# Expert stage of a token, attention and mixture-of-experts block: four elementwise steps of part one made for two units at a time, rings of six

## Chip, cores and metric

The kernel runs on one core of one Trainium2 chip. The metric is the device time of one execution in microseconds (us), as the median of several runs. Engines: TensorE (PE, with its weight loads PEld), VectorE (DVE), ScalarE (ACT), GpSimd (POOL) and SyncE (SP), which here issues all DMAs.

## What is computed

16 images are cut into patches and embedded (37 tokens of 192 each, 592 tokens in all), go through causal attention with 12 heads and a layer norm, and then through a mixture of 8 experts of which each token takes 2. All data is float32. The part that the change touches is the mixture:

```
logits = h @ Wr + br
topk_vals, topk_idx = top_k(logits, 2);  router_scores = softmax(topk_vals)
gu = min(h @ Wgu + bgu, 7.0)                 # all 8 experts: gate and up, 192 columns each
gate, up = gu[..., :192], maximum(gu[..., 192:], -7.0)
activated = (up + 1) * gate * sigmoid(1.702 * gate)
down = activated @ Wd + bd
output = sum over the 2 chosen experts of down * router_score
h = layernorm(h + output)
```

## The kernel before

Each engine has its own program, written out by hand; the order inside an engine is fixed, and semaphores with constant counts tie the engines. TensorE multiplies float32 operands as sums of products of rounded high and low parts, so every activation and weight exists as a `_hi` and a `_lo` tile.

The expert stage works on **units**. The tokens are cut into part one (256 tokens, units 0 to 11) and part two (336 tokens, units 12 to 23); the 8 x 192 inner columns are cut into FT = 12 tiles of 128 rows. A unit is one part and one such tile, held as 128 x 256 or 128 x 336 elements. For each unit there are these steps:

- TensorE, `gate_up` (line 1202): ten matmuls, five into a gate bank and five into an up bank; each kind has two banks, used in turn.
- ScalarE, `gating` (line 601): silu of the gate bank into the ring `silu`.
- VectorE, `ups` (line 887): the up bank into the ring `up`.
- Part one only: TensorE, `spreads` (line 1225), the routing weight of each token spread over the unit's rows, and ScalarE's copy of it to the ring `spread` (line 629). In part two the spread comes by DMA from SP (line 356).
- VectorE, `weighted` (line 901): glu = silu x spread, the routing product. Then `hidden` (line 914): hid = up x glu.
- ScalarE, `hidden_hi` (line 615): the rounded high part of hid. GpSimd, `hidden_lo` (line 449): hid minus it (unit 23's is on VectorE, line 923).
- TensorE, `down` (line 1248, with the bias matmuls of line 1244 ahead of a part's first unit): adds hid_hi and hid_lo times the down weights into banks that stay open over the whole part. It waits first for the unit's count of `hid_lo_done`.

All four compute engines run the loop `for u in range(LAST_STEP)`, and `due(u, step)` tells which units of a kind fall to step u. gate and up of unit u belong to step u, a spread to step u+3, glu, hid, hid_hi and hid_lo to step u+4 (a little sooner from unit 10 on: units 10 and 11 both fall to step 14), down to step u+7, later u+6 and less: units 0 to 4 in steps 7 to 11, units 5 and 6 in step 12, 7 in step 13, 8 and 9 in step 14, 10 in step 15, 11 in step 16. Within a step TensorE's list is: gate and up, a spread, downs. VectorE's is: glu and hid of the units due, then `ups`, then the routing of part two, which is `choose` in pieces (lines 827 to 851) in steps 7 to 9 and `share_out` (lines 863, 868) in step 9. TensorE turns that routing (`routes`, line 1210) at the end of step 10. ScalarE's list is: silu, spread copy, hid_hi, and single pieces such as the two halves of part two's h1 (step 3) and the shares (step 8). GpSimd has only hid_lo here.

The rings `up`, `silu`, `glu`, `hid`, `hid_hi`, `hid_lo` have seven slots, unit u in slot u % 7; `spread` has 7 + 5, and SP loads part two's first five tiles into the additional slots and waits with the rest until all products of part one are made. A writer waits until the slot's former user is done: for hid_hi and hid_lo this is the down product of unit u - 7.

Of the kernel before, what the change touches and what calls it, by code (L numbers as in the profile page):

```python
# [22 lines left out]
F32 = mybir.dt.float32  # L23
# [3 lines left out]
ALU = mybir.AluOpType  # L27
ACT = mybir.ActivationFunctionType
# [20 lines left out]
FT = EXPERTS * INNER // P  # L49
# [15 lines left out]
ALPHA, LIMIT, EPS = 1.702, 7.0, 1e-5  # L65
SILU_LIMIT = ALPHA * LIMIT / (1.0 + math.exp(-ALPHA * LIMIT))
# [15 lines left out]
def part_range(part):  # L82

    a, b = PARTS[part]
    return a * P, min(b * P, TOKENS) - a * P


def build_program(nc, x_t, w_emb, small, w_qk, w_v, w_o, sel, w_experts, out):
    with ExitStack() as ctx:
# [3 lines left out]
        def sem(name):  # L93
            return ctx.enter_context(nc.semaphore(name))
# [55 lines left out]
        with ExitStack() as att:  # L150
# [21 lines left out]
            prob_sum = sb(att, "prob_sum", [PAIR_TOKENS, 2, HEADS])  # L172
            prob_inv = sb(att, "prob_inv", [PAIR_TOKENS, 2, HEADS])
        NMAX = part_range(1)[1]
        SPREAD_MORE = 5
        route_w = sb(ctx, "route_w", [EXPERTS, NMAX])
        route_dram = nc.dram_tensor("route_dram", (EXPERTS, NMAX), F32, kind="Internal").ap()
        GU_RING, RING = 7, 7
        up = sb(ctx, "up", [P, GU_RING, NMAX])
        silu = sb(ctx, "silu", [P, RING, NMAX])  # L180
        spread = sb(ctx, "spread", [P, RING + SPREAD_MORE, NMAX])
        glu = sb(ctx, "glu", [P, RING, NMAX])
        hid = sb(ctx, "hid", [P, RING, NMAX])
        hid_hi = sb(ctx, "hid_hi", [P, RING, NMAX], F32R)
        hid_lo = sb(ctx, "hid_lo", [P, RING, NMAX], F32R)
# [43 lines left out]
        spread_done, up_done, silu_done, bg_done = (  # L229
            sem(n) for n in ("spread_done", "up_done", "silu_done", "bg_done"))  # L230
        glu_done, hid_done, hid_lo_last = sem("glu_done"), sem("hid_done"), sem("hid_lo_last")
        half_gap_done = sem("half_gap_done")
        hid_hi_done, hid_lo_done, down_ps = sem("hid_hi_done"), sem("hid_lo_done"), sem("down_ps")
# [8 lines left out]
        units = [(part, t) for part in range(2) for t in range(FT)]  # L242
        UNITS = len(units)
# [10 lines left out]
        def due(u, step):  # L254

            lag, first, sooner = step

            def upto(v):
                return min(UNITS, v + 1 - lag + sum(v >= c for c in sooner)) if v >= first else 0
            return range(upto(u - 1), upto(u))  # L260

        LO_ON_DVE = 1
        LAST_STEP = UNITS + DOWN[0] - len(DOWN[2])
# [2 lines left out]
        def tiles_down(u):  # L266

            return sum(PARTS[part][1] - PARTS[part][0] for part, _ in units[:u + 1])
# [26 lines left out]
        def spread_slot(u):  # L295

            part, t = units[u]
            if part == 0:
                return u % RING
            return RING + t if t < SPREAD_MORE else t - SPREAD_MORE  # L300

# [29 lines left out]
        def _(sp):  # L331
# [20 lines left out]
            for t in range(FT):  # L352
                if t == SPREAD_MORE:
                    sp.wait_ge(glu_done, FT)
# [19 lines left out]
        def _(pool):  # L374
# [68 lines left out]
            def hidden_lo(u):  # L443
# [3 lines left out]
                if u >= RING:  # L447
                    pool.wait_ge(down_ps, tiles_down(u - RING))
                pool.tensor_tensor(hid_lo[:, r, 0:n], hid[:, r, 0:n], hid_hi[:, r, 0:n].bitcast(F32),  # L449
                                   ALU.subtract).then_inc(hid_lo_done, 1)  # L450

            for u in range(LAST_STEP):
                for v in due(u, LO):
                    if v < UNITS - LO_ON_DVE:
                        hidden_lo(v)


# [1 line left out]
        def _(act):  # L459
# [149 lines left out]
            def hidden_hi(u):  # L609
                n = part_range(units[u][0])[1]  # L610
                r = u % RING
                act.wait_ge(hid_done, u + 1)
                if u >= RING:
                    act.wait_ge(down_ps, tiles_down(u - RING))
                act.activation(hid_hi[:, r, 0:n], hid[:, r, 0:n], ACT.Copy).then_inc(hid_hi_done, 1)  # L615

            for u in range(LAST_STEP):
                if 1 < u < UNITS:
                    gating(u)
                if u == 2:  # L620
                    route_rounded(0)
                for v in due(u, SPREAD):
                    if v >= FT:
                        continue
                    n = part_range(units[v][0])[1]
                    act.wait_ge(spread_ps, v + 1)
                    if v >= RING:
                        act.wait_ge(glu_done, v - RING + 1)
                    act.activation(spread[:, v % RING, 0:n], bank[spread_bank(v)][:, 0:n], ACT.Copy,  # L629
                                   scale=1.0 / ALPHA)\  # L630
                        .then_inc(spread_done, 1)
                for v in due(u, HIDDEN):
                    hidden_hi(v)
                if u == 10:
                    route_rounded(1)
                if u == FIRST_PART_DOWN + 3:
                    act.wait_ge(mv2_done, 2)
                    act.activation(std[:, 0:2], mv[:, 0:2, 1], ACT.Sqrt, bias=eps[:]).then_inc(std2_done, 1)
                if u == 3:
                    h1_rounded(1)  # L640
                if u == 8:
                    shares(1)
# [10 lines left out]
        def _(dve):  # L653
# [251 lines left out]
            def hidden(u):  # L905
# [5 lines left out]
                if u >= RING:  # L911
# [2 lines left out]
                dve.scalar_tensor_tensor(out=hid[:, r, 0:n], in0=up[:, u % GU_RING, 0:n], scalar=1.0 - LIMIT,  # L914
                                         in1=glu[:, r, 0:n], op0=ALU.max, op1=ALU.mult).then_inc(hid_done, 1)

            def hidden_lo(u):
                n = part_range(units[u][0])[1]
                r = u % RING
                dve.wait_ge(hid_hi_done, u + 1)  # L920
                if u >= RING:
                    dve.wait_ge(down_ps, tiles_down(u - RING))
                dve.tensor_tensor(hid_lo[:, r, 0:n], hid[:, r, 0:n], hid_hi[:, r, 0:n].bitcast(F32),
                                  ALU.subtract).then_inc(hid_lo_last, 1)
# [49 lines left out]
            choose(0, [3, 4])  # L974
            for u in range(LAST_STEP):
                for v in due(u, HIDDEN):
                    if v < UNITS - 1:
                        weighted(v)
                    hidden(v)
                if u == UNITS - 1:  # L980
                    weighted(u)
                if 0 < u < UNITS:
                    ups(u)
                if u == 0:
                    share_out(0)
                if u == 2:
                    route_rests(0)
                if u == 4:
                    h1_rests(1)
                if u in (7, 8, 9):  # L990
                    choose(1, [(0, 2, 4)[u - 7]])
                for v in due(u, LO):
                    if v >= UNITS - LO_ON_DVE:
                        hidden_lo(v)
                if u in (7, 8):
                    choose(1, [(1, 3)[u - 7]])
                if u == 9:
                    share_out(1)
                if u == 11:
                    route_rests(1)  # L1000

                if u == FIRST_PART_DOWN:
                    sum_h1(0)
                    sum_h1(1)
                if u == FIRST_PART_DOWN + 2:
                    sum_stats(0, 1)
                if u == FIRST_PART_DOWN + 5:
                    results(0, (0, 1))
# [403 lines left out]
```

## Time and profile before

| | |
|---|---|
| runs | 120.80, 120.85, 120.99 us |
| median | 120.85 us |
| profiled execution, its own time | 120.78 us |
| its span, first to last instruction | 119.0 us |
| around the span | 1.78 us |
| granted TensorE clock, mean | 0.990 of 2.4 GHz |
| busy: TensorE, its loads | 110.0, 104.5 us |
| busy: VectorE, ScalarE, GpSimd | 96.9, 71.3, 67.8 us |

The profile shows one execution. Times in it are us from the start of the span. A busy time is the sum of the engine's instructions; matmuls overlap in the pipeline, so their durations add up to more than the time they take. A row of the timeline gives the start, the duration, the engine, the line of the kernel, the tiles with their shapes, and in brackets how long the engine was idle before and who released it. An instruction of VectorE or ScalarE can be listed as beginning before the former has ended, as the tail of one lies over the head of the next. The expert loop's step 2 begins at about 59.4 us with line 1202, and the last matmul ends at about 113.5 us.

### The profile page before, as it was taken

To read this page: it belongs to the slowest core of one execution; us is meant where nothing else is said; L and a number is where in the kernel's file an instruction comes from. 1 tells how busy PE (TensorE), PEld (TensorE's weight loads), DVE (VectorE), ACT (ScalarE), POOL (GpSimd) and SP (SyncE) were. 2 spreads that over 40 slices of the span, in tenths; PEclk is the share of its full clock that TensorE was granted. 3 is DMA by queue.
4 is the path that set the end of the run, shared out by engine and by line. 5 is a ranking of instruction groups with operands and counts; after the bars stand their busy time and mean duration, and the time that the engine had idled before them with its cause. 6 is when DMAs were issued, how large, how long until landed. Compare 5 with 4: busy or idle time off the path is not lost.

```text
span 119.0 us, 2668 instructions
## 1 busy us (share of the span) xinstructions
PE 110.0 (92%) x943; PEld 104.5 (88%) x943; DVE 96.9 (81%) x243; ACT 71.3 (60%) x159; POOL 67.8 (57%) x70
## 2 busy tenths in 40 slices
PE   6879988999999999999999999999999999999930
PEld 2469888989999998999999999999999999999920
DVE  6659998979997778378869999996699999897760
ACT  4396476844667675794979566664454349814540
POOL 8899955992999997755052343423445543353300
PEclk9999999999999999999999999999999999999995
DMA  3999970007144554100000000015275200001002
GB/s 77 353 399 418 402 269 6 0 3 199 44 123 128 143 157 141 49 0 6 0 3 0 0 8 0 0 47 164 88 136 198 71 0 8 3 0 66 0 0 87
DMA packets 6061, 11.28 MB, mean 95 GB/s; under 512 B 712, under 2 KB 3232, under 8 KB 6048
## 3 DMA queue, kind: packets, MB, share of 16 engines
q1 hardware_dynamic: 6048, 11.12, 28.7%
q8 instruction: 7, 0.11, 0.4%
q14 instruction: 6, 0.05, 0.1%
HBM read 10.65 MB, written 0.47 MB: 93 GB/s over the span
## 4 chain that ended last, share of the span: by engine, by line
PE 73%; DVE 13%; issue 4%; DMA 3%; ACT 3%; SPq 1%; DVEq 0%
PE bank L1202 26%; PE bank L1248 15%; PE bank L1117 7%; PE bank L1101 5%; PE bank L1064 4%; PE bank L1142 4%; DVE x_lo L669 3%; DMA we_raw<-w_emb 3%; PE bank L1128 2%; PE bank L1096 2%; PE bank L1152 1%; PE bank L1225 1%; PE bank L1164 1%; DVE h_alo L708 1%; ACT we_sb L507 1%
## 5 line engine op out<-in xcount | busy, mean ns | idle before, releaser
L449 POOL TENSOR_TENSOR hid_lo<-hid,hid_hi 128x256 fp32r<-128x256 f32 (+1 forms) x23 | 20.5, 895 | 28.8 <-ACT hid_hi L615 27.8
L419 POOL TENSOR_TENSOR experts_lo<-stage,experts_hi 128x704 fp32r<-128x704 f32 x12 | 20.1, 1681 | 7.2 <-ACT experts_hi L531 7.2
L601 ACT ACTIVATE silu<-bank,bg_scaled 128x256 f32<-128x256 f32 (+1 forms) x24 | 12.0, 502 | 10.2 <-PE bank L1202 10.0
L914 DVE SCALAR_TENSOR_TENSOR hid<-up,glu 128x256 f32<-128x256 f32 (+1 forms) x24 | 16.7, 695 | 0.9
L1248 PE MATMUL bank<-experts_hi,hid_lo 128*128 128x192 f32 (+1 forms) x60 | 16.2, 270 | 0.0
L1248 PE MATMUL bank<-experts_lo,hid_hi 128*128 128x192 f32 (+1 forms) x60 | 16.2, 269 | 0.0
L615 ACT ACTIVATE hid_hi<-hid 128x256 fp32r<-128x256 f32 (+1 forms) x24 | 10.7, 448 | 9.2 <-DVE hid L914 8.2
L1248 PE MATMUL bank<-experts_hi,hid_hi 128*128 128x192 f32 (+1 forms) x60 | 16.1, 268 | 0.0
L1202 PE MATMUL bank<-h_ahi,experts_hi 128*128 128x256 f32 (+1 forms) x48 | 15.0, 313 | 0.0
L887 DVE TENSOR_SCALAR up<-bank,bu 128x256 f32<-128x256 f32 (+1 forms) x24 | 12.5, 520 | 3.0 <-PE bank L1202 2.9
L1202 PE MATMUL bank<-h_bst,experts_lo 128*128 128x256 f32 (+1 forms) x48 | 14.3, 298 | 0.0
L1202 PE MATMUL bank<-h_bst,experts_hi 128*128 128x256 f32 (+1 forms) x48 | 14.3, 297 | 0.0
L1202 PE MATMUL bank<-h_ahi,experts_lo 128*128 128x256 f32 (+1 forms) x48 | 14.3, 297 | 0.0
L1202 PE MATMUL bank<-h_alo,experts_hi 128*128 128x256 f32 (+1 forms) x48 | 14.2, 297 | 0.0
L901 DVE SCALAR_TENSOR_TENSOR glu<-silu,spread 128x256 f32<-128x256 f32 (+1 forms) x24 | 12.7, 530 | 1.5 <-ACT spread L629 1.2
L1248 PEld LDWEIGHTS bank<-experts_hi,hid_hi 128*128 128x128 f32 (+1 forms) x60 | 11.0, 183 | 0.0
L1248 PEld LDWEIGHTS bank<-experts_lo,hid_hi 128*128 128x128 f32 (+1 forms) x60 | 11.0, 183 | 0.0
L1248 PEld LDWEIGHTS bank<-experts_hi,hid_lo 128*128 128x128 f32 (+1 forms) x60 | 10.9, 182 | 0.0
L431 POOL TENSOR_TENSOR probs<-expd,prob_inv 74x444 f32<-74x444 f32 x8 | 7.4, 930 | 3.5 <-DVE prob_inv L765 3.5
L531 ACT ACTIVATE experts_hi<-stage 128x704 fp32r<-128x704 f32 x12 | 9.2, 778 | 0.0
L1202 PEld LDWEIGHTS bank<-h_ahi,experts_hi 128*128 128x128 f32 x48 | 9.1, 189 | 0.1
L1202 PEld LDWEIGHTS bank<-h_ahi,experts_lo 128*128 128x128 f32 x48 | 9.1, 189 | 0.0
(168 smaller groups left out, 317.0 us busy)
## 6 DMA issues: line engine op xcount, KB each, us to landing
stage<-w_experts SPq DMA_DIRECT2D x12, 352.0 KB, 3.1
x_raw<-x_t SPq DMA_DIRECT2D x6, 296.0 KB, 4.9
spread<-route_dram SPq DMA_DIRECT2D x8, 168.0 KB, 3.7
sel_raw<-sel SPq DMA_DIRECT2D x1, 768.0 KB, 7.7
spread<-route_dram SPq DMA_DIRECT2D x8, 84.0 KB, 3.6
we_raw<-w_emb SPq DMA_DIRECT2D x1, 480.0 KB, 3.9
wqk_raw<-w_qk SPq DMA_DIRECT2D x1, 384.0 KB, 6.1
out<-result SPq DMA_DIRECT2D x2, 192.0 KB, 2.0
```

The costliest lines, as they stand in the source:

```text
L419: pool.tensor_tensor(experts_lo[:, lot, cols], stage[:, k % STAGES, :], experts_hi[:, lot, cols].bitcast(F32), ALU.subtract).then_inc(spli ...
L431: pool.tensor_tensor(probs[:, p % 2, :].rearrange("q (h k) -> q h k", h=HEADS), expd[:, p % 2, :].rearrange("q (h k) -> q h k", h=HEADS), ...
L449: pool.tensor_tensor(hid_lo[:, r, 0:n], hid[:, r, 0:n], hid_hi[:, r, 0:n].bitcast(F32), ALU.subtract).then_inc(hid_lo_done, 1)
L531: act.activation(experts_hi[:, lot, cols], stage[:, k % STAGES, :], ACT.Copy).then_inc(split_hi, 1)
L601: act.activation(silu[:, u % RING, 0:n], bank[GATE_BANK[u % 2]][:, 0:n], ACT.Silu, bias=bg_scaled[:, t:t + 1], scale=ALPHA).then_inc(silu_ ...
L615: act.activation(hid_hi[:, r, 0:n], hid[:, r, 0:n], ACT.Copy).then_inc(hid_hi_done, 1)
L887: dve.tensor_scalar(up[:, u % GU_RING, 0:n], bank[UP_BANK[u % 2]][:, 0:n], bu1[:, t:t + 1], LIMIT + 1.0, ALU.add, ALU.min).then_inc(up_don ...
L901: dve.scalar_tensor_tensor(out=glu[:, r, 0:n], in0=silu[:, r, 0:n], scalar=SILU_LIMIT, in1=spread[:, spread_slot(u), 0:n], op0=ALU.min, op ...
L914: dve.scalar_tensor_tensor(out=hid[:, r, 0:n], in0=up[:, u % GU_RING, 0:n], scalar=1.0 - LIMIT, in1=glu[:, r, 0:n], op0=ALU.max, op1=ALU.m ...
L1117: mm = pe.matmul(bank[VALUES_BANK[p % 2]][0:KEYS, m * D:(m + 1) * D], h[:, m * PAIRS + p].rearrange("d v k -> d (v k)"), wt[:, r, :], star ...
L1202: mm = pe.matmul(ps, wt[:, lot, w], h[:, t0:t0 + n], start=(k == 0), stop=(k == 4))
L1248: mm = pe.matmul(acc(i), h[:, u % RING, cols], wt[:, t // TL, down_weights(t)], start=False, stop=(t == FT - 1 and k == 2), skip_group_che ...
```

## The change

For the units of part one (below TOGETHER = 12), `weighted`, `hidden`, `hidden_hi` and `hidden_lo` are made for two units in one instruction each. `both(v)` is true for the odd units: when an odd unit v falls due, the instruction for v-1 and v is issued on a tile of 2 x 256 elements (two neighbouring slots), waits for the inputs of both, and raises its semaphore by two. When an even unit falls due nothing is issued. Units 12 to 23 are made one by one as before. TensorE's program, `gating`, `ups` and the spread copies are not edited, and `down` waits for the same counts. The rings have six slots (so a pair never wraps around), `spread` has 6 + 6.

```diff
--- before.py
+++ after.py
@@ -172,10 +172,10 @@
             prob_sum = sb(att, "prob_sum", [PAIR_TOKENS, 2, HEADS])
             prob_inv = sb(att, "prob_inv", [PAIR_TOKENS, 2, HEADS])
         NMAX = part_range(1)[1]
-        SPREAD_MORE = 5
+        SPREAD_MORE = 6
         route_w = sb(ctx, "route_w", [EXPERTS, NMAX])
         route_dram = nc.dram_tensor("route_dram", (EXPERTS, NMAX), F32, kind="Internal").ap()
-        GU_RING, RING = 7, 7
+        GU_RING, RING = 6, 6
         up = sb(ctx, "up", [P, GU_RING, NMAX])
         silu = sb(ctx, "silu", [P, RING, NMAX])
         spread = sb(ctx, "spread", [P, RING + SPREAD_MORE, NMAX])
@@ -259,6 +259,12 @@
                 return min(UNITS, v + 1 - lag + sum(v >= c for c in sooner)) if v >= first else 0
             return range(upto(u - 1), upto(u))
 
+        TOGETHER = FT
+
+        def both(v):
+
+            return v < TOGETHER and v % 2 == 1
+
         LO_ON_DVE = 1
         LAST_STEP = UNITS + DOWN[0] - len(DOWN[2])
         FIRST_PART_DOWN = next(u for u in range(LAST_STEP) if FT - 1 in due(u, DOWN))
@@ -449,9 +455,20 @@
                 pool.tensor_tensor(hid_lo[:, r, 0:n], hid[:, r, 0:n], hid_hi[:, r, 0:n].bitcast(F32),
                                    ALU.subtract).then_inc(hid_lo_done, 1)
 
+            def hidden_lo_two(u):
+                n = part_range(units[u][0])[1]
+                r = u % RING
+                pool.wait_ge(hid_hi_done, u + 2)
+                if u >= RING:
+                    pool.wait_ge(down_ps, tiles_down(u + 1 - RING))
+                pool.tensor_tensor(hid_lo[:, r:r + 2, 0:n], hid[:, r:r + 2, 0:n],
+                                   hid_hi[:, r:r + 2, 0:n].bitcast(F32), ALU.subtract).then_inc(hid_lo_done, 2)
+
             for u in range(LAST_STEP):
                 for v in due(u, LO):
-                    if v < UNITS - LO_ON_DVE:
+                    if both(v):
+                        hidden_lo_two(v - 1)
+                    if TOGETHER <= v < UNITS - LO_ON_DVE:
                         hidden_lo(v)
 
 
@@ -614,6 +631,14 @@
                     act.wait_ge(down_ps, tiles_down(u - RING))
                 act.activation(hid_hi[:, r, 0:n], hid[:, r, 0:n], ACT.Copy).then_inc(hid_hi_done, 1)
 
+            def hidden_hi_two(u):
+                n = part_range(units[u][0])[1]
+                r = u % RING
+                act.wait_ge(hid_done, u + 2)
+                if u >= RING:
+                    act.wait_ge(down_ps, tiles_down(u + 1 - RING))
+                act.activation(hid_hi[:, r:r + 2, 0:n], hid[:, r:r + 2, 0:n], ACT.Copy).then_inc(hid_hi_done, 2)
+
             for u in range(LAST_STEP):
                 if 1 < u < UNITS:
                     gating(u)
@@ -630,7 +655,10 @@
                                    scale=1.0 / ALPHA)\
                         .then_inc(spread_done, 1)
                 for v in due(u, HIDDEN):
-                    hidden_hi(v)
+                    if both(v):
+                        hidden_hi_two(v - 1)
+                    if v >= TOGETHER:
+                        hidden_hi(v)
                 if u == 10:
                     route_rounded(1)
                 if u == FIRST_PART_DOWN + 3:
@@ -914,6 +942,30 @@
                 dve.scalar_tensor_tensor(out=hid[:, r, 0:n], in0=up[:, u % GU_RING, 0:n], scalar=1.0 - LIMIT,
                                          in1=glu[:, r, 0:n], op0=ALU.max, op1=ALU.mult).then_inc(hid_done, 1)
 
+            def weighted_two(u):
+
+                n = part_range(units[u][0])[1]
+                r, s = u % RING, spread_slot(u)
+                dve.wait_ge(silu_done, u + 2)
+                dve.wait_ge(spread_done, u + 2)
+                if u >= RING:
+                    dve.wait_ge(hid_done, u - RING + 2)
+                dve.scalar_tensor_tensor(out=glu[:, r:r + 2, 0:n], in0=silu[:, r:r + 2, 0:n], scalar=SILU_LIMIT,
+                                         in1=spread[:, s:s + 2, 0:n], op0=ALU.min, op1=ALU.mult)\
+                    .then_inc(glu_done, 2)
+
+            def hidden_two(u):
+
+                n = part_range(units[u][0])[1]
+                r = u % RING
+                dve.wait_ge(glu_done, u + 2)
+                dve.wait_ge(up_done, u + 2)
+                if u >= RING:
+                    dve.wait_ge(hid_hi_done, u - RING + 2)
+                    dve.wait_ge(hid_lo_done, u - RING + 2)
+                dve.scalar_tensor_tensor(out=hid[:, r:r + 2, 0:n], in0=up[:, r:r + 2, 0:n], scalar=1.0 - LIMIT,
+                                         in1=glu[:, r:r + 2, 0:n], op0=ALU.max, op1=ALU.mult).then_inc(hid_done, 2)
+
             def hidden_lo(u):
                 n = part_range(units[u][0])[1]
                 r = u % RING
@@ -974,6 +1026,11 @@
             choose(0, [3, 4])
             for u in range(LAST_STEP):
                 for v in due(u, HIDDEN):
+                    if both(v):
+                        weighted_two(v - 1)
+                        hidden_two(v - 1)
+                    if v < TOGETHER:
+                        continue
                     if v < UNITS - 1:
                         weighted(v)
                     hidden(v)
```

## Rows read from the trace of the kernel before

**Rows 1.** Page: its first line, and busy time, share and instructions of TensorE.

```profile
span 119.0 us, 2668 instructions
...
PE 110.0 (92%) x943; PEld 104.5 (88%) x943; DVE 96.9 (81%) x243; ACT 71.3 (60%) x159; POOL 67.8 (57%) x70
```

**Rows 2.** Waits of TensorE's matmuls: us in total, times, longest; first and last of six.

```profile
PE bank L1020 <- DVE zeros_bf L654: 1.2, 1, 1.2
...
PE bank L1142 <- ACT ctx_t L575: 0.3, 1, 0.3
```

**Rows 3.** Windows: length, busy us (instructions) by engine, clock, DMA share, GB/s.

```profile
89.40:113.50 24.10, 24.10 (x195) 24.07 (x194) 21.03 (x39) 12.92 (x23) 10.65 (x11) 1.00 0.13 41
```

**Rows 4.** Timeline, single instructions: start us, us, engine, line, output<-inputs, shapes.

```profile
54.61 1.67 POOL L419 TENSOR_TENSOR experts_lo<-stage,experts_hi 128x704 fp32r<-128x704 f32 x1 [1.18 <-ACT experts_hi L531]
...
86.93 0.50 DVE L901 SCALAR_TENSOR_TENSOR glu<-silu,spread 128x336 f32<-128x336 f32 x1
...
88.43 0.49 ACT L615 ACTIVATE hid_hi<-hid 128x336 fp32r<-128x336 f32 x1 [1.01 <-DVE hid L914]
...
96.69 0.91 POOL L449 TENSOR_TENSOR hid_lo<-hid,hid_hi 128x336 fp32r<-128x336 f32 x1 [0.96 <-PE bank L1248]
```

**Rows 5.** Timeline of step 14 and 15: units 10 and 11.

```profile
84.74 0.38 ACT L629 ACTIVATE spread<-bank 128x256 f32<-128x256 f32 x1 [0.35 <-PE bank L1225]
...
85.21 0.43 DVE L901 SCALAR_TENSOR_TENSOR glu<-silu,spread 128x256 f32<-128x256 f32 x1 [1.01 <-ACT spread L629]
...
85.51 0.74 POOL L449 TENSOR_TENSOR hid_lo<-hid,hid_hi 128x256 fp32r<-128x256 f32 x1 [1.58 <-ACT hid_hi L615]
...
85.67 0.86 DVE L914 SCALAR_TENSOR_TENSOR hid<-up,glu 128x256 f32<-128x256 f32 x1
...
86.56 0.42 ACT L615 ACTIVATE hid_hi<-hid 128x256 fp32r<-128x256 f32 x1 [1.13 <-DVE hid L914]
...
87.06 0.96 POOL L449 TENSOR_TENSOR hid_lo<-hid,hid_hi 128x256 fp32r<-128x256 f32 x1 [0.81 <-ACT hid_hi L615]
...
87.41 0.25 PE L1248 MATMUL bank<-experts_hi,hid_hi 128*128 128x192 f32 x1
```

**Rows 6.** Timeline of steps 13 and 14: units 9 and 8.

```profile
82.70 0.41 ACT L615 ACTIVATE hid_hi<-hid 128x256 fp32r<-128x256 f32 x1
...
84.54 0.25 PE L1248 MATMUL bank<-experts_hi,hid_hi 128*128 128x192 f32 x1
```

**Rows 7.** Timeline of steps 4 to 7: unit 4's up, unit 1's product, unit 0's down.

```profile
63.65 0.48 DVE L887 TENSOR_SCALAR up<-bank,bu 128x256 f32<-128x256 f32 x1
...
65.20 0.43 DVE L901 SCALAR_TENSOR_TENSOR glu<-silu,spread 128x256 f32<-128x256 f32 x1
...
68.33 0.25 PE L1244 MATMUL bank<-bd_hi,route_st 128*128 128x192 f32 x1
```

**Rows 8.** Timeline of the routing beside steps 8 to 10.

```profile
57.52 0.14 DVE L843 TENSOR_TENSOR gap<-top 128x2 f32<-128x2 f32 x1
...
70.51 0.28 PE L1202 MATMUL bank<-h_bst,experts_lo 128*128 128x256 f32 x1
...
71.21 0.48 DVE L887 TENSOR_SCALAR up<-bank,bu 128x256 f32<-128x256 f32 x1
...
72.02 0.56 DVE L843 TENSOR_TENSOR gap<-top 128x3 f32<-128x3 f32 x1
...
72.70 0.42 DVE L901 SCALAR_TENSOR_TENSOR glu<-silu,spread 128x256 f32<-128x256 f32 x1
...
74.20 0.85 DVE L863 TENSOR_TENSOR pick<-pick,share 128x24 f32<-128x24 f32 x2
...
75.08 0.18 DVE L868 TENSOR_TENSOR route<-pick 128x24 f32<-128x24 f32 x1
...
75.32 0.49 PE L1210 MATMUL bank<-sm,route 128*8 128x128 f32 x3
```

**Rows 9.** Windows, TensorE alone: length, busy us (instructions), clock, DMA share, GB/s.

```profile
6.00:8.00 2.00, 1.23 (x9) 1.00 1.02 396
```

## The prediction, made before the change was run

> **What bounds the kernel now.** I read four views in this order. First the page: TensorE is busy for 110.0 of the 119.0 us [rows 1]. A busy TensorE need not be what sets the end, so next the waits of TensorE: six kinds are listed, and every one belongs to the embedding, the queries, the values or the projection; no line of the expert stage (1202, 1225, 1244, 1248) has ever waited [rows 2]. Then the windows: of the 24.10 us up to the last matmul it is busy 24.10 [rows 3]. So from step 2 of the expert loop to the last matmul the time is the length of TensorE's own list. The other engines have idle time that costs nothing, and work taken off them gives nothing. What can change the time is a moment at which TensorE arrives at a unit whose parts are not ready: each such lateness goes whole into the end, as no later gap can take it back. So the question is how much room each unit has.
>
> **Operations of two units: their length.** The change replaces, for units 0 to 11, twelve operations of each kind by six on 2x256 elements. No row shows one. From 256 to 336 elements VectorE's product goes from 0.43 to 0.50 us, ScalarE's hid_hi from 0.42 to 0.49, GpSimd's hid_lo from 0.74 to 0.91 [rows 4, 5]. The slope of 256 more elements adds 0.25, 0.22 and 0.54 us; GpSimd's operation of 704 elements took 1.67 us [rows 4], which gives 0.53. So I take 0.68 on VectorE, 0.64 on ScalarE, 1.27 on GpSimd. Each is bounded below by the length for one unit and above by twice that. I take the slope and not an end, because three sizes on GpSimd lie on one line. Saved are about 12 x 0.18 us of VectorE, 6 x 0.20 of ScalarE, 6 x 0.21 of GpSimd: 4.6 us in all, none of it on the path, so 0 from it.
>
> "Perfetto Trace Analysis" of the Trainium skill (section "Optimizing Scalar/DVE Operations") says that larger operations help throughput if the engine is saturated, as each has a fixed access cost (about 60 ns for VectorE on SBUF, an estimate of 0.7 us for the twelve saved). The trace shows the fixed part, and shows too that no one waits for that engine's throughput, so by the rule the sum would gain nothing either.
>
> **Where the even unit is held back.** Unit v of an even number is made when v+1 is due: one step later for units 0 to 8; units 10 and 11 fall due in the same step (14), so nothing moves there, but unit 10 must now wait for its neighbour's input. TensorE takes units 0, 2, 4, 6, 8, 10 in steps 7, 9, 11, 12, 14, 15, and the count it waits for now comes only with the pair. All times below are on the clock of the run before; each lateness is against the start of TensorE's matmul in it. From the end of a hid to its hid_hi pass 0.03 us, from hid_hi to hid_lo 0.08 [rows 5], from the last operation of the routing to its transposes 0.06 [rows 8].
>
> *Units 10 and 11.* The routing spread of unit 11 is copied from its bank at 84.74 and unit 11's product starts at 85.21; unit 10's had been made before, its hid_lo ran from 85.51 and TensorE began its down product at 87.41 [rows 5]. Now both products start at 85.21. hid starts 0.46 [rows 5] + 0.25 later, 85.92, ends 86.60; hid_hi 86.63 to 87.27; hid_lo 87.35 to 88.62; TensorE at 88.68. Late by **1.27 us**. With the bounds for all four operations: 0.02 (each as short as for one unit) to 2.0.
>
> *Units 8 and 9.* ScalarE's hid_hi stands in its list behind the copy of spread 10 and started at 82.70; TensorE's down product of unit 8 at 84.54 [rows 6]. 82.70 + 0.64 + 0.08 + 1.27 + 0.06 = 84.75: 0.21 late. This one is not added: spread 11 stands ahead of it in TensorE's list, so the chain of units 10 and 11 runs on beside this stall and the 1.27 above contains it.
>
> *Units 0 and 1.* Unit 1's product started at 65.20 after the parts of part two's h1 on VectorE [rows 7]. In step 4 line 887 no longer stands behind unit 0's two operations (it began at 63.65 [rows 7]) and only waits for its matmul; I estimate that the list comes 0.1 earlier, 65.10. Then 65.81 hid, 66.49 its end, hid_hi to 67.16, hid_lo 67.24 to 68.51, TensorE 68.57 against 68.33 [rows 7]: **0.24 late** (0 to 0.9 by the bounds).
>
> *Units 2 and 4* have a whole step of some 2 us more and come in time. *Unit 6* is made in step 11 and taken as the second of step 12; with the same lengths its hid_lo ends, by my estimate, half a microsecond ahead of its turn. 0 for the three.
>
> *What stands behind the new waits.* ScalarE's hid_hi of a pair waits for both hids, and the next silu and the next spread copy stand behind it: in step 14 the next silu begins after 87.27, a few tenths later than now, and its bank is wanted again only two steps on; in step 5 the spread copy of unit 3 gets 0.6 later, to about 67.8, and the product of units 2 and 3 with it, a unit pair with 2 us of room. GpSimd has nothing else in its list. VectorE's product of two waits for the later spread, and behind it stands line 887, whose bank is wanted again two steps on. 0 for these.
>
> **A longer hold of the shared port.** VectorE operations with two SBUF inputs stand while GpSimd works: hid beside a hid_lo took 0.86 us, not 0.43, and ended as that one's 0.74 us had passed [rows 5]. Who is behind such an operation matters: the route of part two. Its lines 863 (two operations, 0.85 us) and 868 end at 75.26 and TensorE's transposes of it start at 75.32, directly on it [rows 8]: no room at all. The walk after the change: unit 8's up is evacuated when its matmul ends, 70.51 + 0.28 and a hop of 0.04 (estimate, by the hops above), 70.83 and not 71.21; line 843 starts 0.81 later, 71.64, and with GpSimd idle then takes 0.14 as for part one; 0.12 on [rows 8] the product of units 4 and 5 starts, 71.90; its hid is 72.61 to 73.29; hid_hi to 73.96; hid_lo 74.04 to 75.31. Line 863 comes 1.50 us after the product in the run before [rows 8], now 2.00, so 73.90; 868 cannot start before GpSimd has the port, and waits until 75.31. It ends at 75.46 if it alone is held, at 75.65 if the second of 863 is. Against 75.26: I take **0.25 us** late (0 to 0.4; nothing if the route slips in ahead). The page "SBUF — State Buffer" of the Trainium skill (section "SBUF: two separate sides") calls the shared port pair an exclusive lock for the whole instruction. By a sharing of bandwidth instead, this term would be near 0 and the sum 1.5; the rows just read agree with the lock.
>
> **Rings of six.** hid_hi and hid_lo of unit u now wait for the down product of unit u-6. The closest to look at is unit 16: its hid_lo was at 96.69 [rows 4], unit 10's down product at 87.41 [rows 5] and now 1.3 later. Eight us of room: 0. VectorE's and ScalarE's waits on each other point to a unit that stands five or more steps back in the same lists: 0. SP issues six spreads of part two ahead of its wait, not five, and units 12 to 17 thus lie ready earlier, while unit 18 is first used in step 20: 0. If that cover were gone, it would show as a wait of VectorE's product in part two, on which TensorE is two steps from depending.
>
> **The sum.** 1.27 + 0.24 + 0.25 = 1.76 us of TensorE waits, none of which is given back. On the profiled execution: span 119.0 + 1.76 = 120.8, with the 1.78 us around it (120.78 - 119.0) 122.54. That run is 0.07 below the median 120.85, so 122.6 for the median.
>
> **The rivals.**
> - *No stall (120.8, not slower).* The four operations for two units cost together about what those for one do, 2.0 us in place of 3.3. Then units 10 and 11 are ready at 87.43 against 87.41. It decides from the point where the chain of four is under 2.0 us. Against it: the slopes of [rows 4, 5]. A gain over that is not to be had, as TensorE's list is unchanged. 0.05.
> - *Only part of it (121.1 to 121.6).* The doubles come near 0.55, 0.5 and 1.05 us, and the route and unit 0 are in time: 0.7 late at unit 10, 121.5. 0.06.
> - *A drop of TensorE's clock.* After a stall of 1.3 us TensorE would run at 1.2 GHz and not 2.4. Part two's 24.10 us [rows 3] hold eleven steps of 2.2; one of them at half speed is 2.2 more, 124.8. Against it: TensorE stood still for 0.8 of 2 us between 6 and 8 us, and the granted clock stayed at 1.00, the upper level [rows 9]. "TensorE: Matmul & The Clock Gate" of the Trainium skill (section "What's actually happening") has such a fall after idle time; these rows hold none for stalls of this size. 0.04.
> - *More stalls (123.4 to 124).* The doubles are nearer twice the single ones, so that unit 10 is 2.0 late, the route 0.4 and unit 0 0.6. 0.07.
>
> **How the numbers follow.** The forecast, stalls of 0.9 to 2.6 us, gets the remaining 0.76; 0.02 are for a gain by something not named. The range: at its lower end the chain of unit 10 is 0.4 shorter and the other terms half, 121.6; at its upper end 2.6 us, 123.5. Chances, with 0.2% (0.24 us) as about what a measurement of this kernel can tell from none: faster 0.02, within it 0.05 (no stall), slower 0.93 (all others).
>
> **What would show it.** In the profile after: TensorE waits at line 1248 for GpSimd's hid_lo once near 1.1 us (step 15) and once near 0.2 (step 14); a wait at line 1244 in step 7; one at line 1210 for line 868. The two-unit operations of 2x256 at 0.68, 0.64 and 1.27 us; all else of TensorE's list as long as before, part two only shifted; no wait at a ring. Wrong would be: no wait at 1248, a double hid_lo under 1.0 us, or a clock under 1.00.

## The result and the profile after

| | before | after |
|---|---|---|
| median | 120.92 us (4 runs) | 123.45 us (4 runs, 123.12 to 123.62) |
| ratio | | 1.0202, 95% interval 1.0181 to 1.0222 |
| profiled execution | 120.78 us | 123.62 us |
| its span | 119.0 us | 121.8 us |
| VectorE, ScalarE, GpSimd busy | 96.9, 71.3, 67.8 us | 93.4, 70.9, 64.7 us |

The changed kernel is slower by 2.5 us. Its lines stand lower in the file: 1259 is gate and up (1202 before), 1282 the spreads (1225), 1301 and 1305 the down products (1244, 1248), 1267 the transposes of the routing (1210), 953 and 966 the two-unit glu and hid, 640 hid_hi, 464 hid_lo, 929, 942, 632 and 455 the same for one unit, 654 the spread's copy (629), 915 `ups` (887), 891 and 896 the last steps of the routing (863, 868). In the versions tried below a line can stand a few lines away.

The page: its first line, the busy times, and the granted clock of TensorE in 40 slices of the span (9 is 90% of 2.4 GHz or more):

```profile
span 121.8 us, 2638 instructions
...
PE 111.5 (92%) x943; PEld 104.7 (86%) x943; DVE 93.4 (77%) x231; ACT 70.9 (58%) x153; POOL 64.7 (53%) x64
...
PEclk9999999999999999999999999999999999999997
```

The other engines lost 7.0 us of work between them (5.7 of it inside the expert stage, where 4.6 were reckoned) and the kernel gained none of it, as [rows 1, 3] had it. What the run before had no line for is in the waits of TensorE's matmuls (us in total, times, longest), at three lines of the expert stage:

```profile
PE bank L1305 <- POOL hid_lo L464: 1.0, 1, 1.0
...
PE bank L1301 <- POOL hid_lo L464: 0.3, 1, 0.3
...
PE bank L1267 <- DVE route L896: 0.2, 1, 0.2
```

To see their full price, and not the idle part alone, read the starts of TensorE's matmuls around them in the timeline:

```profile
68.43 0.28 PE L1282 MATMUL bank<-route_st,sel_sb 128*128 128x256 f32 x1
...
68.99 0.36 PE L1301 MATMUL bank<-bd_hi,route_st 128*128 128x192 f32 x1 [0.28 <-POOL hid_lo L464]
...
69.19 0.27 PE L1301 MATMUL bank<-bd_lo,route_st 128*128 128x192 f32 x1
...
75.94 0.27 PE L1305 MATMUL bank<-experts_lo,hid_hi 128*128 128x192 f32 x1
...
76.44 0.49 PE L1267 MATMUL bank<-sm,route 128*8 128x128 f32 x3 [0.23 <-DVE route L896]
...
85.59 0.28 PE L1282 MATMUL bank<-route_st,sel_sb 128*128 128x256 f32 x1
...
85.96 0.35 PE L1305 MATMUL bank<-experts_hi,hid_hi 128*128 128x192 f32 x1
...
88.79 0.32 PE L1259 MATMUL bank<-h_bst,experts_lo 128*128 128x336 f32 x1
...
90.14 0.35 PE L1305 MATMUL bank<-experts_hi,hid_hi 128*128 128x192 f32 x1 [1.02 <-POOL hid_lo L464]
...
90.33 0.28 PE L1305 MATMUL bank<-experts_hi,hid_lo 128*128 128x192 f32 x1
```

The steps from start to start that were 0.11, 0.14, 0.12 and 0.15 us in the kernel before are now 0.56, 0.50, 0.37 and 1.35: 0.45, 0.36, 0.25 and 1.20 more. After each wait for a down product the second matmul starts 0.19 or 0.20 us after the first, not 0.09: another 0.1 each, three times. I call this 0.1 the refilling; what TensorE does in it no run shows. Unit 0 thus costs 0.56, the routing 0.36, unit 8 0.36, unit 10 1.30: **2.58 us**.

Is that all? A length inside one profile tells it without what varies ahead of the expert stage: from VectorE's first `up` to its first statistics of the last tiles. Timeline of the kernel before, then of the changed one:

```profile
57.62 0.49 DVE L887 TENSOR_SCALAR up<-bank,bu 128x256 f32<-128x256 f32 x1
...
113.53 0.37 DVE L942 BATCH_NORM_STATS2 stats<-bank 128x6 f32<-128x192 f32 x1 [0.67 <-PE bank L1248]
```

```profile
57.83 0.49 DVE L915 TENSOR_SCALAR up<-bank,bu 128x256 f32<-128x256 f32 x1
...
116.35 0.37 DVE L994 BATCH_NORM_STATS2 stats<-bank 128x6 f32<-128x192 f32 x1 [0.67 <-PE bank L1305]
```

55.91 us before and 58.52 after, 2.61 more. I call it the stage length below; it is read from one execution of each kernel. The 0.21 us by which the stage began later here are not the change's: the program ahead of it is the same in all kernels, and its start lies between 57.50 and 58.15 us.

The group of the two-unit hid_lo (count, busy time, mean ns of one, idle before); the other three stand in the timelines of the next section:

```profile
L464 POOL TENSOR_TENSOR hid_lo<-hid,hid_hi 128x512 fp32r<-128x512 f32 x6 | 7.7, 1288 | 19.9 <-ACT hid_hi L640 17.0 <-issue 2.9
```

glu and hid are 0.69 us, hid_hi 0.63, hid_lo 1.29: the lengths foretold (0.68, 0.64, 1.27), against [rows 4, 5] for one unit.

### The profile page after: what moved, and what is told of

Same layout as the page of the kernel before. It is cut to its first block and busy times, and to the rows that moved or that the text cites. A ratio compares the mean times of both kernels' runs of the same rounds, so it can differ in the third digit from the quotient of the medians.

```text
span 121.8 us, 2638 instructions
## 1 busy us (share of the span) xinstructions
PE 111.5 (92%) x943; PEld 104.7 (86%) x943; DVE 93.4 (77%) x231; ACT 70.9 (58%) x153; POOL 64.7 (53%) x64
## 5 line engine op out<-in xcount | busy, mean ns | idle before, releaser
L464 POOL TENSOR_TENSOR hid_lo<-hid,hid_hi 128x512 fp32r<-128x512 f32 x6 | 7.7, 1288 | 19.9 <-ACT hid_hi L640 17.0
L455 POOL TENSOR_TENSOR hid_lo<-hid,hid_hi 128x336 fp32r<-128x336 f32 x11 | 10.8, 991 | 13.4 <-ACT hid_hi L632 13.4
L942 DVE SCALAR_TENSOR_TENSOR hid<-up,glu 128x336 f32<-128x336 f32 x12 | 9.0, 751 | 0.5
L1259 PEld LDWEIGHTS bank<-h_alo,experts_hi 128*128 128x128 f32 x48 | 9.0, 188 | 0.0
```

Of the source, the lines that this page charges most:

```text
L464: pool.tensor_tensor(hid_lo[:, r:r + 2, 0:n], hid[:, r:r + 2, 0:n], hid_hi[:, r:r + 2, 0:n].bitcast(F32), ALU.subtract).then_inc(hid_lo_do ...
L1259: mm = pe.matmul(ps, wt[:, lot, w], h[:, t0:t0 + n], start=(k == 0), stop=(k == 4))
```

## Why the terms came out larger: two chains

Timeline of the chain of units 10 and 11, to be read against [rows 5]:

```profile
85.91 0.39 ACT L654 ACTIVATE spread<-bank 128x256 f32<-128x256 f32 x1 [0.34 <-PE bank L1282]
...
86.49 0.69 DVE L953 SCALAR_TENSOR_TENSOR glu<-silu,spread 128x512 f32<-128x512 f32 x1 [2.46 <-ACT spread L654]
...
87.27 0.69 DVE L966 SCALAR_TENSOR_TENSOR hid<-up,glu 128x512 f32<-128x512 f32 x1
...
88.05 0.63 ACT L640 ACTIVATE hid_hi<-hid 128x512 fp32r<-128x512 f32 x1 [1.76 <-DVE hid L966]
...
88.81 1.27 POOL L464 TENSOR_TENSOR hid_lo<-hid,hid_hi 128x512 fp32r<-128x512 f32 x1 [2.91 <-issue]
```

and of units 0 and 1, against [rows 7]:

```profile
65.31 0.69 DVE L953 SCALAR_TENSOR_TENSOR glu<-silu,spread 128x512 f32<-128x512 f32 x1
...
66.09 0.69 DVE L966 SCALAR_TENSOR_TENSOR hid<-up,glu 128x512 f32<-128x512 f32 x1
...
66.88 0.63 ACT L640 ACTIVATE hid_hi<-hid 128x512 fp32r<-128x512 f32 x1 [1.34 <-DVE hid L966]
...
67.65 1.29 POOL L464 TENSOR_TENSOR hid_lo<-hid,hid_hi 128x512 fp32r<-128x512 f32 x1 [5.24 <-ACT hid_hi L640]
```

From the spread's copy to TensorE pass 4.23 us (85.91 to 90.14); I had reckoned 3.94. The operations are as long as I took them. The hops between them are not: copy to product 0.58 from start to start (0.47 before), end of the product to hid 0.09 (0.03), hid to hid_hi 0.09 (0.03), hid_hi to hid_lo 0.13 (0.08). That is 0.28 of the 0.29. The last hop, to TensorE, is 0.06 as before. So the longer hops are those into an operation of two units, whoever releases it, and not those out of one. (In the run dve below hid is made for two units and raises by two, hid_hi for one, and the hop between them is 0.03 to 0.04.) In the chain of units 0 and 1 the product starts just where I put it (65.10 plus the 0.21 of the later stage), and TensorE comes 3.68 us after it and not 3.47. The chain of waits shows an entry of its own between the end of that hid and its hid_hi, on the queue of ScalarE (start, us, what), and then the operation:

```profile
66.82 0.02 ACTq L637
...
66.88 0.64 ACT hid_hi L640
```

## The experiments

The theory: the change costs only where TensorE arrives at a unit or at the routing before it is ready. The rivals: the smaller rings hold somebody up; each pair costs by itself, wherever it stands (2.5 us by six is 0.42); VectorE's share alone does it; part two suffers. The kernel before, run beside them, had a median of 120.92 us for the changed kernel, 121.08 for rings to t8, 120.86 for later to inc1 and 121.03 for the last two. The ratio is not the quotient of two medians, and the two differ by up to 0.3%.

| kernel | median, us | ratio (95%) | stage length, above 55.91 |
|---|---|---|---|
| changed | 123.45 | 1.0202 (1.0181 to 1.0222) | 2.61 |
| rings | 121.00 | 1.0020 (0.9986 to 1.0053) | 0.06 |
| roomy | 121.43 | 1.0034 (1.0003 to 1.0065) | 0.43 |
| t10 | 122.61 | 1.0132 (1.0088 to 1.0175) | 1.41 |
| t8 | 122.08 | 1.0095 (1.0068 to 1.0122) | 0.93 |
| later | 122.67 | 1.0152 (1.0093 to 1.0210) | 1.66 |
| lo45 | 123.23 | 1.0183 (1.0142 to 1.0223) | 2.21 |
| dve | 122.25 | 1.0102 (1.0063 to 1.0140) | 1.32 |
| inc1 | 122.88 | 1.0152 (1.0110 to 1.0194) | 1.97 |
| route11 | 123.31 | 1.0177 (1.0152 to 1.0202) | 2.18 |
| later_route11 | 121.21 | 1.0012 (0.9984 to 1.0041) | 0.22 |

All diffs are against the changed kernel.

**rings.** The rings of six and no pairs.

```diff
-        TOGETHER = FT
+        TOGETHER = 0
```

> Rings of six (and SP's six early spreads) with every unit made alone, so none of the two-unit operations. Theory (TensorE loses only where a pair makes an even unit late): 120.9 us, no wait of TensorE at lines 1248/1244/1210's successors. Rival (the smaller rings hold somebody up): 121.3 us or more, up to the whole 123.4.

No difference that the interval can tell from none, and the stage is 0.06 us longer. So the rings, and SP's six early spreads, are by the stage length not more than 0.06 of the 2.61. That rival is out.

**t10 and t8.** The last pair, then the last two, taken back.

```diff
-        TOGETHER = FT
+        TOGETHER = 10    # t8: 8
```

> All pairs but the last: units 10 and 11 alone, as before the change. Theory: the wait ahead of unit 10's down product goes (TensorE's starts moved there from 1.3 to 2.6 us behind the kernel before), the one ahead of unit 8's of about 0.4 stays: 0.45 + 0.40 + 0.4 = 1.25 above before, 122.2 us. Rival (same cost for each pair): 123.0 us.

> Pairs for units 0 to 7 alone. Theory: only the wait ahead of unit 0's down product (0.5) and that for the routing of part two (0.4) are left: 121.8 us. Rival (same cost for each pair): 122.6 us.

The last pair alone is worth 1.20 us of stage length, the fifth 0.48: no equal price for each. t8 keeps unit 0's wait and the routing's, 0.56 + 0.36 = 0.92 by the starts in the changed kernel, and has 0.93. t10 was to lie at 1.25 and is at 1.41, since unit 8's wait did not stay as it was. Timeline of t10:

```profile
84.74 0.42 DVE L942 SCALAR_TENSOR_TENSOR hid<-up,glu 128x256 f32<-128x256 f32 x1
...
84.84 1.46 POOL L464 TENSOR_TENSOR hid_lo<-hid,hid_hi 128x512 fp32r<-128x512 f32 x1 [4.01 <-PE bank L1305]
...
86.36 0.36 PE L1305 MATMUL bank<-experts_hi,hid_hi 128*128 128x192 f32 x1 [0.26 <-POOL hid_lo L464]
```

Unit 10's product and hid, single again and ready early, run where the pair 8 and 9 wants its hid_lo, which takes 1.46 us and not 1.29. The step to unit 8's down product is 0.54 us and not 0.37. The one who waits for the port can be GpSimd too.

**roomy.** Pairs only for units 2 and 3, 6 and 7, which I had given room.

```diff
-            return v < TOGETHER and v % 2 == 1
+            return v in (3, 7)
```

(and the conditions for the single operations likewise, for all units but these four)

> Rings of six, and pairs only for units 2+3 and 6+7, whose down products come late enough. Theory: the two-unit operations cost nothing where the pair has room, 120.9 us, TensorE waits for neither. Rival (each pair costs about the same, 2.5 / 6 = 0.42 us): 121.75 us.

A miss for the theory as I had put it, though not for equal prices either: 0.43 above before and not 0.87. Of it 0.34 are at one place, and 0.06 are those of the run rings. Timeline of roomy:

```profile
69.54 1.28 POOL L464 TENSOR_TENSOR hid_lo<-hid,hid_hi 128x512 fp32r<-128x512 f32 x1 [2.30 <-ACT hid_hi L640]
...
69.62 1.48 DVE L929 SCALAR_TENSOR_TENSOR glu<-silu,spread 128x256 f32<-128x256 f32 x1
...
75.58 0.49 PE L1267 MATMUL bank<-sm,route 128*8 128x128 f32 x3 [0.21 <-DVE route L896]
```

No down product is waited for. But the pair's hid_lo of 1.28 us holds VectorE's next product for 1.48 us, the list behind it ends in the routing, and the routing had no room: TensorE's transposes, normally 0.14 after the matmul ahead of them, come 0.48 after it. So a pair can be in time for TensorE and still cost, through the list of the engine that it keeps waiting.

**lo45.** GpSimd's operation beside the routing in two halves.

```diff
-                    if both(v):
+                    if both(v) and v == 5:
+                        hidden_lo(v - 1)
+                        hidden_lo(v)
+                    elif both(v):
                         hidden_lo_two(v - 1)
```

> As the changed kernel, but GpSimd makes hid_lo of units 4 and 5 in two operations of one unit each. Theory (the routing's line 868 stood 1.28 us behind GpSimd's one long operation for the shared port): it gets in after the first of about 0.74 us or before, TensorE's wait at the transposes of the routing goes or nearly, 0.4 less: 123.05 us. Rival (VectorE reaches the routing late because of its own longer operations): the wait stays, 123.4 us.

The changed kernel around the routing, then lo45, both as the timeline has them:

```profile
71.59 0.48 DVE L915 TENSOR_SCALAR up<-bank,bu 128x256 f32<-128x256 f32 x1 [0.28 <-PE bank L1259]
...
75.05 1.29 POOL L464 TENSOR_TENSOR hid_lo<-hid,hid_hi 128x512 fp32r<-128x512 f32 x1 [2.62 <-ACT hid_hi L640]
...
75.11 1.28 DVE L896 TENSOR_TENSOR route<-pick 128x24 f32<-128x24 f32 x1
```

```profile
74.92 0.74 POOL L455 TENSOR_TENSOR hid_lo<-hid,hid_hi 128x256 fp32r<-128x256 f32 x1 [2.55 <-ACT hid_hi L643]
...
75.04 0.66 DVE L899 TENSOR_TENSOR route<-pick 128x24 f32<-128x24 f32 x1
```

Line 896 needs 0.18 us by itself [rows 8], stood for 1.28 behind the long hid_lo and ends 0.05 after it (75.05 + 1.29 = 76.34, 76.39). With the work in two halves (0.74 us the first) it gets in after the first: 0.66. The stage is 0.40 us shorter and the routing's wait gone: its transposes start 0.11 us after the matmul ahead. The interval of the medians does not tell lo45 from the changed kernel; the stage length and the timeline do. The hold by GpSimd's long operation is shown.

**dve.** VectorE's two operations for two units, the other engines' for one.

```diff
                     if both(v):
-                        hidden_hi_two(v - 1)
+                        hidden_hi(v - 1)
+                        hidden_hi(v)
```

(and on GpSimd every unit alone)

> VectorE's product and hid for two units, ScalarE's hid_hi and GpSimd's hid_lo for one each, as before. Theory: hid of unit 10 is as late as in the changed kernel but hid_hi (0.42) and hid_lo (0.74) are short: of the 1.65 us at units 8 to 11 about 0.85 stay (0.64 - 0.42 + 1.29 - 0.74 = 0.77 and a bit of the hops less), unit 0's wait (0.5) goes, the routing's goes: 121.75 us. Rival (VectorE's half is harmless): 120.9 us.

VectorE's half is not harmless: 1.32 us stay. Timeline of dve, TensorE at unit 10 and VectorE in the routing:

```profile
74.26 0.69 DVE L890 TENSOR_TENSOR pick<-pick,share 128x24 f32<-128x24 f32 x1
...
88.80 0.36 PE L1304 MATMUL bank<-experts_hi,hid_hi 128*128 128x192 f32 x1 [0.75 <-POOL hid_lo L455]
```

The step to unit 10's first matmul is 1.07 us, 0.92 too long, with 0.1 of refilling 1.0; I had 0.85. The routing keeps 0.2: the two single operations of GpSimd follow each other at once and hold line 890 for 0.69 us and then 895. The waits at units 0 and 8 went. So VectorE's share alone makes half of the loss, and not all of it.

**inc1.** A two-unit operation raises its semaphore by one; every wait counts accordingly.

```diff
+        def raised(v):
+            return v // 2 + 1 if v < FT else FT // 2 + v - FT + 1
-                act.wait_ge(hid_done, u + 2)
+                act.wait_ge(hid_done, raised(u + 1))
...
-                act.activation(hid_hi[:, r:r + 2, 0:n], hid[:, r:r + 2, 0:n], ACT.Copy).then_inc(hid_hi_done, 2)
+                act.activation(hid_hi[:, r:r + 2, 0:n], hid[:, r:r + 2, 0:n], ACT.Copy).then_inc(hid_hi_done, 1)
```

> As the changed kernel, but a two-unit operation raises its semaphore by one and every wait counts accordingly. In the changed kernel the hops from glu to hid, hid to hid_hi and hid_hi to hid_lo took 0.09, 0.10 and 0.14 us against 0.03, 0.04 and 0.08 before. Theory A (raising by two is sent as two events): hops are as before, three of them at 0.06 on each of two late chains, about 0.4 us less: 123.05 us. Theory B (the end of a longer operation is seen later): hops stay, 123.4 us.

Timeline of inc1, units 10 and 11:

```profile
85.53 0.39 ACT L658 ACTIVATE spread<-bank 128x256 f32<-128x256 f32 x1 [0.35 <-PE bank L1286]
...
86.00 0.69 DVE L957 SCALAR_TENSOR_TENSOR glu<-silu,spread 128x512 f32<-128x512 f32 x1 [2.35 <-ACT spread L658]
...
86.73 0.69 DVE L970 SCALAR_TENSOR_TENSOR hid<-up,glu 128x512 f32<-128x512 f32 x1
...
87.46 0.63 ACT L644 ACTIVATE hid_hi<-hid 128x512 fp32r<-128x512 f32 x1 [1.54 <-DVE hid L970]
...
88.17 1.28 POOL L468 TENSOR_TENSOR hid_lo<-hid,hid_hi 128x512 fp32r<-128x512 f32 x1 [2.69 <-ACT hid_hi L644]
...
89.50 0.35 PE L1309 MATMUL bank<-experts_hi,hid_hi 128*128 128x192 f32 x1 [0.82 <-POOL hid_lo L468]
```

The hops are those of the kernel before: 0.47 from start to start of copy and product, 0.04 to hid, 0.04 to hid_hi, 0.08 to hid_lo. From copy to TensorE 3.97 us, where I had reckoned 3.94. The stage is 0.64 us shorter than with raises by two. By the starts, unit 0 gives 0.18 of it and unit 10 0.20, the two chains that I had counted (0.4); the rest, which I had not, is the routing's 0.23 and 0.05 at unit 8. The medians say the same less sharply (0.57 us lower, the intervals of the two ratios overlapping a little). That an operation's end is seen later because it is longer is out. In the changed kernel the chain of waits showed an entry of ScalarE's queue in the hop from hid to hid_hi; here the operations, their sizes and their order are the same, and only the raise and the counts differ. Theory A's reason, two events at the end of an operation, does not fit where the time is lost: the hop out of an operation that raises by two is as short as before (to TensorE 0.06), the hop into one is longer. Why a raise by two puts such an entry ahead of its operation, no run here shows.

**later.** All pairs, with TensorE's down products moved behind them.

```diff
-        DOWN = (7, 7, (12, 14, 17, 19, 21))
+        DOWN = (8, 8, (12, 15, 16, 17, 19, 21))
```

> All six pairs, and TensorE's down products moved so that each pair falls behind its hid_lo: units 4 and 5 in step 12, 6 in 13, 7 in 14, 8 and 9 in 15, 10 and 11 in 16; units 0 to 3 in steps 8 to 11. TensorE's work is the same. Theory: no wait at a down product, only the 0.4 us at the routing: 121.3 us. Rival (the doubled operations cost by themselves, wherever the products stand): near 123.4 us.

A miss of 1.4 us, and an instructive one. All three waits at the down products of part one are gone, and one line has taken their place. Timeline of later:

```profile
75.06 1.25 DVE L896 TENSOR_TENSOR route<-pick 128x24 f32<-128x24 f32 x1
...
76.36 0.49 PE L1267 MATMUL bank<-sm,route 128*8 128x128 f32 x3 [1.31 <-DVE route L896]
```

TensorE's list had lost the down product of step 7, so it reached the transposes of the routing earlier, and had to wait for line 896, which ends where it ended in the changed kernel: the transposes come 1.58 us after the matmul ahead, 1.44 too long. I had taken that wait as a fixed 0.4; it is the distance between two lists, and moving one of them changes it.

**route11 and later_route11.** The transposes of the routing, with ScalarE's and VectorE's steps on them, one step later; alone, and with the later products.

```diff
-                if u == 10:
+                if u == 11:
                     routes(1)
```

(likewise route_rounded(1) in step 11 and route_rests(1) in step 12)

> The changed kernel with the transposes of the routing one step later and nothing else. Theory: the wait of 0.38 us (and 0.02 of filling) there goes and the three at down products stay as they are: 0.4 less than the changed kernel, 123.05 us, and no other wait grows. Rival (the later spreads of part two hurt, or the waits at units 8 and 10 grow by what TensorE is earlier): 123.4 us.

> All six pairs, the down products in the later order of the run before, and the transposes of part two's routing (with ScalarE's and VectorE's steps on them) one step later, in step 11. In the run with later products alone TensorE waited 1.46 us at these transposes, which VectorE's line 896 released at the same moment as in the changed kernel, and nowhere else. Theory (the pairs cost only through what TensorE arrives at too early): no wait is left, 120.9 us, no difference to the kernel before. Rival (part two's spreads, which go over DRAM after the routing, then come too late for unit 12 and make a new wait; or a further wait takes the place): 121.5 us or more.

route11 takes 0.43 us off the stage, the routing's wait, and the three others stay to 0.01 us (0.45, 0.24 and 1.20 us too long, and the refilling). Its median is only 0.14 lower, and the interval of the ratio does not tell it from the changed kernel; as for lo45, the stage length does. later_route11 is the test of the whole account: the same six pairs, the same operations on every engine, only in places where TensorE does not come too early, and of 2.61 us 0.22 are left, a median that can't be told from the kernel before. What is left sits mostly at unit 19, in part two:

```profile
105.24 0.25 PE L1305 MATMUL bank<-experts_lo,hid_hi 128*80 128x192 f32 x1
...
105.44 0.36 PE L1305 MATMUL bank<-experts_hi,hid_hi 128*128 128x192 f32 x1
...
105.64 0.27 PE L1305 MATMUL bank<-experts_hi,hid_lo 128*128 128x192 f32 x1
```

TensorE's first matmul of unit 19 and the second come 0.20 us after the one ahead and not 0.09. That is a wait of a tenth and the refilling after it, and the traces show where it comes from. First the kernel before at unit 12's hid, then later_route11 at the same place, and its hid_lo of units 18 and 19:

```profile
87.46 0.93 DVE L914 SCALAR_TENSOR_TENSOR hid<-up,glu 128x336 f32<-128x336 f32 x1
```

```profile
87.16 1.29 POOL L464 TENSOR_TENSOR hid_lo<-hid,hid_hi 128x512 fp32r<-128x512 f32 x1 [2.90 <-PE bank L1305]
...
87.24 1.58 DVE L942 SCALAR_TENSOR_TENSOR hid<-up,glu 128x336 f32<-128x336 f32 x1
...
103.34 2.05 POOL L455 TENSOR_TENSOR hid_lo<-hid,hid_hi 128x336 fp32r<-128x336 f32 x2 [2.77 <-ACT hid_hi L632]
```

The long hid_lo of units 10 and 11 holds unit 12's hid, the first of part two, until 88.82. From there to unit 18 GpSimd's hid_lo comes 0.23 to 0.25 us later in the stage than in the kernel before (in the run rings 0.01 to 0.04). At unit 19 TensorE had only about 0.1 us of room (hid_lo ended at 104.98, its matmul began at 105.13); here hid_lo ends at 105.39 and the matmul begins at 105.44. In the changed kernel the hold is there too (unit 12's hid takes 1.55 us), but there TensorE is late by itself and meets nothing. So the last pair reaches into part two. The run later has the same two steps of 0.20 us at unit 19. No version beats the kernel before: TensorE's list has the same work in all of them.

## Right and wrong, step by step

- *The bound.* Right. 7.0 us less work on VectorE, ScalarE and GpSimd brought nothing; only what TensorE waits for moved the time.
- *The rings and SP: 0.* Right, to 0.06 us (rings). For part two no term was named; unit 12's hid behind the last pair's hid_lo was overlooked. It costs nothing in the changed kernel and about 0.2 us once TensorE is no longer late (later_route11).
- *The operations' lengths by the slope.* Right: 0.69, 0.63 and 1.29 us for 0.68, 0.64 and 1.27.
- *Units 10 and 11, with 8 and 9 inside them, 1.27 us.* Right place and mechanism, mis-sized: 1.66. The hops with a raise by two add 0.29, TensorE's refilling 0.1. I took each hop from the kernel before, where every raise is by one, without saying that this was an unseen thing to be bounded. That the wait for unit 8 would be contained in it holds (1.20 more for the last pair, 0.48 for the fifth, and both together 1.68).
- *Units 0 and 1, 0.24 us.* Mis-sized in the same way: 0.56. Of the 0.32 more, 0.19 are hops, 0.11 refilling, the rest the operations' lengths. The product's start, 65.10, was right to the hundredth.
- *The routing, 0.25 us.* Right in cause and place: 0.36. The walk met the start of line 915's evacuation of unit 8 (70.83 plus the 0.21 and 0.55 by then = 71.59; the trace has 71.59) to the hundredth. The range's reason was off: line 863's second operation was not held, only 868, and GpSimd began 0.25 later than reckoned, by the hops.
- *Units 2, 4, 6: 0.* Right for TensorE's products. As a statement on the price of such a pair it was wrong: in roomy the long hid_lo of units 2 and 3 holds VectorE's list and costs 0.34 us at the transposes.
- *The sum.* 1.76 forecast, 2.58 by the starts, 2.53 by the medians. 123.45 lies just inside the range, at 123.5 its upper end; the terms were all short in one direction, since they shared the same hops. That it is inside is luck in part: the bounds were put on the operations' lengths, and neither the hops nor the refilling, which made the difference, had any. The lower end does not follow from its own words either: a chain 0.4 shorter and the other terms halved give 1.1 us of waits and 122.0, not 121.6.
- *The rivals.* No stall, and only part of it: out. More stalls (123.4 to 124) has the measured time inside its interval, as the forecast's range has; its mechanism, doubled operations near twice the single ones, is out (0.69, 0.63 and 1.29 us for 0.43, 0.42 and 0.74). A drop of the clock: out. From 88 to 92 us, around the wait of 1.0 us, the granted clock was 1.00, the upper level (2.4 GHz), and after a wait one start comes late and then all are as before. It fell only behind TensorE's last matmul, to 0.50 in the last 0.8 us of the span, which is the 7 at the end of the row of slices above. The page "TensorE: Matmul & The Clock Gate" of the Trainium skill (section "What's actually happening") has such a fall after idle time; the trace agrees at the kernel's end, and has none at a stall of this size.

## What to carry to other kernels

When one engine is busy without a gap, joining operations of the others saves nothing and can only make something late: for each joined operation compare the end of the whole chain behind it with the start of the bound engine's next use, and then do it again for whoever shares a port or a list with it. A wait that one has measured is a distance between two lists; if one of them is moved, work it out again. And two joined operations may still raise their semaphore by one each, with the waits counted in pairs.

## What was not expected of the hardware

- An operation that raises its semaphore by two began later after its release than the same one raising by one: 0.09 to 0.10, 0.09 to 0.10 and 0.13 to 0.15 us against 0.03 to 0.04, 0.03 to 0.04 and 0.08 on VectorE, ScalarE and GpSimd, and 0.58 against 0.47 from a spread's copy to the product. It cost 0.64 us of 2.61.
- After a wait at a down product TensorE's second matmul started 0.19 to 0.20 us after the first, not 0.09, whether the first was 0.25 or 1.2 us late: about 0.1 us for each wait beside its length.
- VectorE's operations with two SBUF inputs and GpSimd's hold each other up, either way round: line 896 stood 1.28 us for 0.18 of work, and in t10 hid_lo took 1.46 us for 1.29 beside a hid.
